# A four-layer gated cross-attention kernel: the turned context comes from memory, blocks run by row, and no gather ends it

## The diff under test

The host passes a second array, `ctx_turned`, in which the context is already turned. Both pipelines load both layouts of each batch, and their transposes, copies and the two PSUM tiles for them are gone; in the first one both loads are issued from the queue of SyncE instead of ScalarE's. The planning, the loading and the blocks of layer 2 become one stage: blocks are worked through by row (the first 128 rows of each of the eight experts, then the next), each expert's weights have a semaphore of their own, and the first eight blocks wait for one expert's weights at a time. The folding of the weights of layer 3 moves into this stage. `acc` stays in SBUF and the second pipeline copies its rows from there. That pipeline writes a first version of the output (the one for tokens beyond the capacity), scatters with each row its place, factor and residual, and loads the first weights of the third experts; its last routing groups are 2, 1 and 1 batches instead of 4. The third experts scale, add the residual and scatter each tile of 112 rows straight into the output; the gather stage is gone. The lists of both pipelines are written anew for all five engines.

```diff
--- before.py
+++ after.py
+ROW3 = 2 * D + 2
...
 def a0_sync(sync, h, a, k, W, L, scratch):
     b = h.batch
     yield
+    wait_past(sync, h, 'c2_attended', DEPTH)
+    wait_past(sync, h, 'a0_scores', TURNED)
+    sync.dma_start(L['ctx'][:, h.lane, :, 0:D], a['ctx_1024'][b].rearrange("(c p) d -> p c d", p=SC)
+                   ).then_inc(h.sem(f'ctx_in{b % TURNED}'), 16)
+    yield
+    wait_past(sync, h, 'c2_scores', TURNED)
+    sync.dma_start(L['ctxT'][:, b % TURNED, :, :], a['ctx_turned'][b].rearrange("(c p) n -> p c n", p=P)
+                   ).then_inc(h.sem(f'ctx_in{b % TURNED}'), 16)
+    yield
     wait_past(sync, h, 'm2_base', DEPTH)
     sync.dma_start(L['x'][:, h.lane, :], a['x'][b]).then_inc(h.sem(f'x_in{h.lane}'), 16)
     wait_past(sync, h, 'mask16', 2)
...
+def both_landed(h):
+    return h.sem(f'ctx_in{h.batch % TURNED}'), 32 * (h.batch // TURNED + 1)
 def a0_tensor(pe, h, a, k, W, L, scratch):
     ps, ctx = L['ps_a0'], L['ctx'][:, h.lane, :, :]
-    for c in range(KD):
-        yield
-        if c:
-            pe.wait_ge(*h.at('ctx_copied', 0))
-        else:
-            pe.wait_ge(*h.landed('ctx_in'))
-            wait_past(pe, h, 'a0_x', 1)
-        for j in range(NSC):
-            t = pe.transpose(ps[:, j * SC:(j + 1) * SC], ctx[:, j, c * P:(c + 1) * P], k['ident'][0:SC, 0:SC])
-        t.then_inc(h.sem('ctx_turned'), 1)
     yield
     pe.wait_ge(*h.at('a0_normed'))
-    pe.wait_ge(*h.at('ctx_copied', 1))
+    wait_past(pe, h, 'a0_x', 1)
     turn_tile(pe, h, k, ps, own(L, h, 'a0_xh'), 'a0_turned')
     yield
     pe.wait_ge(*h.at('a0_hT'))
     pe.wait_ge(*h.at('mask16'))
+    pe.wait_ge(*both_landed(h))
     scores_of(pe, h, ps, own(L, h, 'a0_hT'), L['ctxT'][:, h.batch % TURNED, :, :], stop=False)
     pe.matmul(ps[0:T, 0:S_CTX], W['minus_big'][:, :], own(L, h, 'mask16'), start=False, stop=True
               ).then_inc(h.sem('a0_scores'), 1)
 def a0_scalar(s, h, a, k, W, L, scratch):
     ps = L['ps_a0']
-    yield
-    wait_past(s, h, 'c2_attended', DEPTH)
-    s.dma_start(L['ctx'][:, h.lane, :, 0:D], a['ctx_1024'][h.batch].rearrange("(c p) d -> p c d", p=SC)
-                ).then_inc(h.sem(f'ctx_in{h.lane}'), 16)
-    for c in range(KD):
-        yield
-        if c == 0:
-            wait_past(s, h, 'c2_scores', TURNED)
-        copy_tile(s, h, h.at('ctx_turned', c), L['ctxT'][:, h.batch % TURNED, c, :], ps[:, 0:S_CTX], 'ctx_copied')
     yield
     copy_tile(s, h, h.at('a0_turned'), own(L, h, 'a0_hT'), ps[:, 0:KD * T], 'a0_hT', scale=D ** -0.5)
...
 FIRST_ORDER = {
     'sync':
...
+        'a0.1 a0.5 a0.4 a0.3*2 a0.5 a0.0*3 a0.1 a0.4 a0.2 a0.1 a0.2*2 a0.3 a0.6 a0.4 a0.5 c1.0*2 c1.1*2 '
...
-def phase_plan_two(nc, a, k, scratch, K2, prefetch):
...
+def phase_experts_two(nc, a, k, scratch, acc, F):
...
+                def load_weights_of(e):
+                    sync.dma_start(w_fc[:, e, :, :], a['L2_ffn_w_fc'][e].rearrange("(c p) n -> p c n", p=P)
+                                   ).then_inc(m.sem(f'fc_in{e}'), 16)
+                    sync.dma_start(w_out[:, e, :, :], a['L2_ffn_w_fcproj'][e].rearrange("(c p) n -> p c n", p=P)
+                                   ).then_inc(m.sem(f'out_in{e}'), 16)
+                def load_rows(j):
                     if j >= RING:
                         sync.wait_ge(m.sem('added'), j - RING + 1)
...
+                for name, src in (('Wq3', 'L3_xattn_Wq'), ('Wk3', 'L3_xattn_Wk')):
+                    sync.dma_start(raw[name][:, :, :], a[src].rearrange("(c p) n -> p c n", p=P)
+                                   ).then_inc(m.sem('raw_in'), 16)
+                load_weights_of(0)
+                sync.wait_ge(m.sem('planned'), 3)
+                for group in (B // TOGETHER - 2, B // TOGETHER - 1):
+                    sync.wait_ge(*sent(k, group))
+                sync.wait_ge(m.sem('tail_zeroed'), 16 * E)
+                sync.wait_ge(k['zeroed'], 16 * (B + 1))
+                load_rows(0)
+                load_rows(1)
+                sync.dma_start(b_out[:, :, :], a['L2_ffn_b_fcproj'].partition_broadcast(P)).then_inc(m.sem('b_out_in'), 16)
+                sync.dma_start(acc[:, 0:EARLY_ROWS, :], base[:, 0:EARLY_ROWS, :]).then_inc(m.sem('acc_in0'), 16)
+                for e in range(1, E):
+                    load_weights_of(e)
+                    if e + 1 < RING:
+                        load_rows(e + 1)
+                sync.dma_start(acc[:, EARLY_ROWS:NJ, :], base[:, EARLY_ROWS:NJ, :]).then_inc(m.sem('acc_in1'), 16)
+                for j in range(RING, NBLK):
+                    load_rows(j)
...
+                def output(j):
+                    if j < E:
+                        pe.wait_ge(m.sem(f'out_in{j}'), 16)
+                        w = lambda f: w_out[:, j, f, :]
+                    else:
+                        e = pe.value_load(expert_i[0:1, j:j + 1], min_val=0, max_val=E - 1)
+                        w = lambda f: w_out[:, bass.ds(e, 1), f, :].rearrange("p o n -> p (o n)")
...
                 def pick(j):
-                    e = v.value_load(K2['expert'][0:1, j:j + 1], min_val=0, max_val=E - 1)
+                    if j < E:
+                        e, w = j, w_fc[:, j, :, :]
+                        b = b_fcT[:, j, :]
+                        v.wait_ge(m.sem(f'fc_in{j}'), 16)
+                    else:
+                        e = v.value_load(expert_i[0:1, j:j + 1], min_val=0, max_val=E - 1)
+                        w = w_fc[:, bass.ds(e, 1), :, :].rearrange("p o c n -> p (o c) n")
+                        b = b_fcT[:, bass.ds(e, 1), :].rearrange("p o n -> p (o n)")
...
-                v.wait_ge(X['fc_in'], 16 * E)
+                v.wait_ge(m.sem('planned'), 3)
                 of = {}
-                for j in range(2):
-                    of[j] = pick(j)
-                    copy_x(j)
-                v.wait_ge(X['acc_in'], 16)
+                of[0] = pick(0)
+                copy_x(0)
+                fold_products()
+                of[1] = pick(1)
+                fold_columns()
+                copy_x(1)
+                v.wait_ge(m.sem('b_out_in'), 16)
+                v.wait_ge(m.sem('acc_in0'), 16)
                 for j in range(NBLK):
                     if j + 2 < NBLK:
                         of[j + 2] = pick(j + 2)
                         copy_x(j + 2)
+                    if j == E + EARLY_ROWS - 1:
+                        v.wait_ge(m.sem('acc_in1'), 16)
                     add(j, of.pop(j))
+                    if j >= 16:
+                        prepare(j - 16)
...
-def phase_combine_two(nc, k, scratch, acc):
...
 def t3_sync(sync, h, a, k, W, L, scratch):
     b = h.batch
     yield
     wait_past(sync, h, 'q3_normed', FOUR_DEPTH)
-    sync.dma_start(L['x'][:, b, :], scratch['x3'][b * T:(b + 1) * T, :]).then_inc(h.sem(f'x_in{h.lane}'), 16)
+    for lo, hi, p, j in pieces_of(b):
+        sync.dma_start(x4_of(L, b)[lo:hi, :], L['acc'][p:p + hi - lo, j, :]).then_inc(h.sem(f'x_in{h.lane}'), 16)
     wait_past(sync, h, 'e3_attended', FOUR_DEPTH)
     sync.dma_start(L['ctx'][:, h.lane, :, :], a['ctx_1024'][b].rearrange("(c p) d -> p c d", p=SC)
                    ).then_inc(h.sem(f'ctx_in{h.lane}'), 16)
-def t3_tensor(pe, h, a, k, W, L, scratch):
-    for c in range(KD):
-        yield
-        if c == 0:
-            pe.wait_ge(*h.landed('ctx_in'))
-        if h.batch >= 1:
-            pe.wait_ge(h.sem('ctx_copied'), KD * (h.batch - 1) + c + 1)
-        for j in range(NSC):
-            t = pe.transpose(L['ps_t3'][c][:, j * SC:(j + 1) * SC], L['ctx'][:, h.lane, j, c * P:(c + 1) * P],
-                             k['ident'][0:SC, 0:SC])
-        t.then_inc(h.sem('ctx_turned'), 1)
-def t3_scalar(s, h, a, k, W, L, scratch):
-    for c in range(KD):
-        yield
-        wait_past(s, h, 'e3_scores', FOUR_TURNED)
-        copy_tile(s, h, h.at('ctx_turned', c), own(L, h, 'ctxT')[:, c, :], L['ps_t3'][c][:, 0:S_CTX], 'ctx_copied')
+    wait_past(sync, h, 'e3_scores', FOUR_TURNED)
+    sync.dma_start(L['ctxT'][:, b % FOUR_TURNED, :, :], a['ctx_turned'][b].rearrange("(c p) n -> p c n", p=P)
+                   ).then_inc(h.sem(f'ctxT_in{b % FOUR_TURNED}'), 16)
+    if b in (16, 18, 20, 22):
+        e = (b - 16) // 4
+        if b % 4 == 0:
+            load_w1(sync, a, L['experts'], e)
+        else:
+            load_w2(sync, a, L['experts'], e)
...
 def o3_sync(sync, h, a, k, W, L, scratch):
     b = h.batch
     yield
-    sync.wait_ge(*h.at('o3_normed'))
-    sync.dma_start(scratch['moe_y3'][E * CAP + b * T:E * CAP + (b + 1) * T, :], L['u'][:, b, :]
-                   ).then_inc(h.sem('u_out'), 16)
+    sync.wait_ge(*h.at('o3_final'))
+    sync.dma_start(L['out'][b], own(L, h, 'o3_final')).then_inc(h.sem(f'final_out{h.par}'), 16)
...
-GROUPS = ((0, 8), (8, 16), (16, 24), (24, 28), (28, 32))
+GROUPS = ((0, 8), (8, 16), (16, 24), (24, 28), (28, 30), (30, 31), (31, 32))
...
         gp.indirect_dma_start(scratch['moe_x3'], bass.IndirectOffsetOnAxis(ap=L['index'][:, b:b + 1], axis=0),
```

(213 more changed lines are left out.)

375 lines of the change are left out of this document (142 added, 233 removed), and 647 rows, old and new, of tables (FIRST_ORDER, FOURTH_ORDER).

## The program it belongs to

```python
x, ctx_1024 = ...            # (32, 112, 256), (32, 375, 256)
# layer 0: attention without weights; SiLU-gated FFN, int weights, hidden 768
# layer 1: attention with Wq, Wk, Wv, Wo; ternary-weight FFN, hidden 1024
# layer 2: attention with one W; self-attention, then 8 experts, each token
#          to its best 2 of 8, out += expert(x) * probability
# layer 3: masked attention with Wq, Wk, Wv; 8 experts of capacity 560, each
#          token to its best 1; ReLU between W1 (256x1024) and W2 (1024x256);
#          a token beyond the capacity keeps its normed row
```

## Where the time went without the edit

| what | before |
|---|---|
| time, median of 3 (lowest to highest) | 2602.38 us (2601.17 to 2603.23) |
| profiled execution: its time, its span | 2606.46 us, 2604.7 us |
| TensorE matmul busy | 2230.3 us, 86% of the span |
| VectorE, ScalarE, GpSimd busy | 1485.8, 989.6, 566.8 us (57%, 38%, 22%) |
| moved by DMA | 142.96 MB, mean 55 GB/s |

### One profiled run, no edit

The page is one execution under the profiler, slowest core; times in us unless marked ns, Lnnn a source line. Parts: engine busy times, 40 slices in busy tenths (PEclk is TensorE's granted clock), DMA queues, the critical chain, the costliest instruction groups (busy, mean ns, idle before and its releaser), DMA issues. The chain is left out here.

```text
span 2604.7 us, 42278 instructions
## 1 busy us (share of the span) xinstructions
PE 2230.3 (86%) x14997; PEld 1874.3 (72%) x14997; DVE 1485.8 (57%) x3948; ACT 989.6 (38%) x2549; POOL 566.8 (22%) x986
## 2 busy tenths in 40 slices
PE   2889999999989999999973099999993999699992
PEld 2677777777878777777752099999993877577781
DVE  3368788888888888888853044444442455411102
ACT  0245465555455455645531033333331544211110
POOL 0122323242423433324221100000001343300004
PEclk9999999999999999999975599999996999899996
DMA  5000001010100101001001900000004222243314
GB/s 172 24 8 26 27 17 50 24 42 28 35 28 26 40 28 44 22 22 34 20 23 35 349 15 20 20 19 20 19 9 135 85 92 81 65 134 101 100 34 122
DMA packets 127950, 142.96 MB, mean 55 GB/s; under 512 B 22160, under 2 KB 117808, under 8 KB 127616
## 3 DMA queue, kind: packets, MB, share of 16 engines
q1 hardware_dynamic: 103520, 109.37, 13.6%
q0 software_dynamic: 6528, 15.84, 2.0%
q10 hardware_dynamic: 17696, 15.05, 1.9%
HBM read 100.40 MB, written 39.81 MB: 54 GB/s over the span
## 5 line engine op out<-in xcount | busy, mean ns | idle before, releaser
L1885 ACT ACTIVATE experts_moe_hiddenT<-experts_moe_h_ps,experts_moe_bias 128x128 f32<-128x128 f32 x504 | 143.7, 368 | 305.9 <-PE experts_moe_h_ps L1843 301.2
L1843 PEld LDWEIGHTS experts_moe_h_ps<-experts_moe_xT,experts_moe_w_now 128*128 128x128 f32 x2016 | 237.7, 194 | 7.4 <-DVE experts_moe_xT L1897 4.2
L1843 PE MATMUL experts_moe_h_ps<-experts_moe_xT,experts_moe_w_now 128*128 128x128 f32 x2016 | 238.3, 277 | 3.6 <-DVE experts_moe_xT L1897 3.6
L1855 PE MATMUL experts_moe_o_ps<-weights_w_out,experts_moe_hiddenT 128*128 x1008 | 227.8, 379 | 0.0
L1855 PEld LDWEIGHTS experts_moe_o_ps<-weights_w_out,experts_moe_hiddenT 128*128 128x128 f32 x1008 | 186.7, 190 | 22.8
L2550 PE MATMUL experts_o_ps<-experts_w,experts_hT 128*112 128x256 f32 x640 | 139.5, 379 | 0.0
L2568 ACT ACTIVATE experts_hT<-experts_h_ps 128x224 f32<-128x224 f32 (+1 forms) x128 | 51.7, 404 | 227.3 <-PE experts_h_ps L2538 227.3
L2550 PEld LDWEIGHTS experts_o_ps<-experts_w,experts_hT 128*112 128x112 f32 x640 | 112.7, 177 | 24.3
L2538 PE MATMUL experts_h_ps<-experts_xT,experts_w 128*128 128x224 f32 (+1 forms) x512 | 124.1, 404 | 0.0
L798 PE MATMUL one_ps_s<-one_s_keys,one_s_qT 128*112 128x448 f32 x256 | 122.8, 561 | 0.0
L2538 PEld LDWEIGHTS experts_h_ps<-experts_xT,experts_w 128*128 128x128 f32 x512 | 98.1, 192 | 25.2 <-issue 1.5
(11 more groups left out here) (427 smaller groups left out, 5365.4 us busy)
## 6 DMA issues: line engine op xcount, KB each, us to landing
experts_w<-in_L_ffn_W_dram SPq DMA_DIRECT2D x16, 1024.0 KB, 6.2
one_ctx<-in_ctx_dram ACTq DMA_DIRECT2D x32, 375.0 KB
four_ctx<-in_ctx_dram SPq DMA_DIRECT2D x32, 375.0 KB
weights_w_fc<-in_L_ffn_w_fc_dram SPq DMA_DIRECT2D x8, 1024.0 KB, 13.9
weights_w_out<-in_L_ffn_w_fcproj_dram SPq DMA_DIRECT2D x8, 1024.0 KB, 12.5
experts_moe_rows<-scratch_moe_x SPq DMA_DIRECT2D x63, 129.5 KB, 2.1
scratch_moe_x<-all_zeros SPq DMA_DIRECT2D x32, 140.0 KB
experts_rows<-scratch_moe_x SPq DMA_DIRECT2D x8, 560.0 KB, 8.8
```

The costliest lines, as they stand in the source:

```text
L1843: mm = pe.matmul(h_ps[use % 4][:, f % 4 * P:(f % 4 + 1) * P], w_now[:, j % 2, c, f * P:(f + 1) * P], xT[:, j % 2, c * P:(c + 1) * P], star ...
L1855: mm = pe.matmul(o_ps[j % 2][:, 0:D], hT[:, j % 2, f * P:(f + 1) * P], w_out[:, bass.ds(e, 1), f, :].rearrange("p o n -> p (o n)"), start= ...
L1885: s.activation(hT[:, j % 2, f * P:(f + 1) * P], h_ps[use % 4][:, f % 4 * P:(f % 4 + 1) * P], ACT.Gelu_apprx_tanh, bias=bias[:, j % 2, f:f ...
```

## Measured

The kernel needs nearly the same time, 0.46% more.

The changed kernel takes 2620.02 us (median of 8 executions, 2609.76 to 2624.57) against 2605.52 us (8 executions, 2601.17 to 2615.81) of the kernel before, run beside it on the same chip: a ratio of 1.0046 with a 95% interval of 1.0024 to 1.0068. It is slower by 0.46%, where 2438 us was forecast. The execution profiled took 2620.74 us, with a span of 2618.9 us.

A forecast was written before the change was run, and what follows sets the result against it. TensorE was taken to bound both pipelines. Savings of 28 + 26 + 44 + 16 + 4 + 46 = 164 us from 2602 us gave 2438 us, 8 times in 10 between 2400 and 2475 us.

The forecast's parts named there:

- First pipeline: forecast 28 us faster: First pipeline: removing its 32.7 us of transposes, all on the limiting engine TensorE, was to save 28 us.
- booked as eating some 5 us of a gain: Start of the first pipeline: eight context loads ahead of the first `x` eat some of the transposes' 32.7 us, leaving 28.
- Boundary and second pipeline: forecast 46 us faster: Second pipeline's transposes 26 us, `acc` kept and weights folded earlier 16, prefetched weights and smaller last groups 4.
- subtract 5 us for contention: Second pipeline: 5 us taken off the transposes' 31 for added DMA traffic, leaving 26.
- well above half: Second pipeline: second context layout, wider scattered rows and weights raise its DMA share of 0.25 well above half.
- Gap and blocks: forecast 44 us faster: 72 us gap before the blocks: 2 MB of weights needed first, not 16; some 25 us stay, minus 44.
- loading hides behind the blocks once they run: Blocks: an expert's 2.1 MB load in 6.4 us, less than a block's 7.3 us, so loading hides.
- The end: forecast 46 us: Gather at the end: of its 51 us only the last tile's scatter remains, minus 46 us.
- The named way to slower: Rewritten lists fit badly, first pipeline's TensorE share falls 0.90 to 0.77, 183 us more, near 2650 us; slower: chance 0.04.

## Review

### Why the prediction was wrong

**The main cause.** The change lightened TensorE but put more work on the sync engine's queue, which issues in the order of a fixed list, in an order that held the loads back: eight context loads stood ahead of the first `x`, and later five stores in a row, each waiting for its batch, ahead of the next loads. Two edits of that order alone each give back more than the 14.5 us by which the kernel got slower. With the loads of the second pipeline listed ahead of the stores the kernel took 2580.8 us instead of 2620.0, and that stretch 37.9 us less; with `x` of the first two batches issued first, and the contexts behind it in the order of the batches, it took 2600.2 us, and the first pipeline 19.0 us less. They were not run together. They show why the kernel got slower, and are some 57 of the 178 us between the 164 us forecast as gained and the 14.5 us lost. With the first pipeline's old form put back it took 2575.6 us.

**First pipeline: forecast 28 us faster, measured 54.9 us slower.** The failed step is that 32.7 us of transposes, all on the limiting engine, were booked as 28 us of time. With the second layout loaded and the transposes gone, but the lists as before (contexts issued by ScalarE, `x` ahead of the second layout on the sync queue), the stage ended at 1424.1 us and the kernel took 2580.1 us; with the whole old form, the transposes on TensorE included, 1424.5 us and 2575.6 us. TensorE's busy time differed by 17.9 us (1215.9 against 1233.7) and became idle time. It was not the loads' traffic: with 26 of the 32 loads left out the stage ended at 1432.1 us and the kernel took 2579.6 us.

A part was the ring of seven `x` slots: the list issues the next `x` only when a batch has left its slot, and VectorE waited 15.7 us for it; with an eighth slot, and `x` and its mask issued one batch earlier, the stage ended at 1412.4 us and the kernel took 2563.1 us. With the whole old form VectorE waited 13.6 us for `x` as well, and the eighth slot was not tried there, so these 12 us are not all the transposes' gain; against the kernel before, which waited 6.0 us for `x` and ended the stage at 1418.3 us, 5.9 of the 28 us are gained. What holds the rest was not separated.

The Trainium skill, in "Perfetto Trace Analysis", section "Identifying the Most-Contended Engine", says that matmul busy share does not measure how close TensorE is to its limit, and to judge by the share of weight loads and by the arithmetic done. This trace agrees: the matmul share before was 0.90, that of weight loads 0.72 (996 of 1383 us), and 17.9 us of matmul time could go without a gain that shows.

The loss has two parts, which the sum that ends the first batch tells apart: it came at 239.6 us before and at 267.7 us after, 28.1 us later, and the other 26.8 us were lost between it and the end. The eight context loads ahead of the first `x`, booked as eating some 5 us of a gain, made the start late: the first matmul on `x` came at 80.5 us, before at 67.7 us. With `x` first it came at 56.4 us, the first batch's sum 22.5 us earlier (245.2 us) and the end of the stage 19.0 us earlier, so a delay in the fill of this pipeline lasts to its end. In the steady part the new lists take 38.3 us a batch against 37.4 before and 37.5 with the old lists and the same loads. VectorE waited for `x` as long with either (16.1 and 15.7 us), and no wait of TensorE there ends on a context load, so the trace points to the engines' lists; but the run with the old lists also had the context loads back on ScalarE's queue, and no run tells the order of the engines and the choice of the queue apart.

**Boundary and second pipeline: forecast 46 us faster, measured 26.0 us slower.** The failed step was to subtract 5 us for contention from the transposes' 31 us and nothing for the order of the queue. The DMA share came to 0.46, less than the "well above half" that was feared; what cost the time was the loads' place in the queue. Five stores in a row, each waiting for its batch, twice kept every load from being issued (25.4 and 27.9 us); VectorE waited 106.8 us for `x` against 42.9 us before, and in the window from 2129 to 2169 us TensorE worked 16.6 of 40 us. With the same bytes and the loads listed ahead, the stretch took 309.3 instead of 347.2 us, 11.9 us better than before the change, and the waits fell to 64.9 us. The other 34 us of the forecast were not traced further; the waits for `x` that are left, more than before the change, may be the traffic or the engines' lists.

**Gap and blocks: forecast 44 us faster, measured 22.5.** The gap shrank by 47.0 us, but the blocks grew by 24.5. The step that failed is that loading hides behind the blocks once they run: TensorE waited for no weights, but for rows. The rows of the sixth block stood behind every expert's weights and the rest of `acc` on the one queue: their load was issued at 1545.0 us, some 20 us after their slot had come free, landed 14.7 us later, and TensorE waited 17.0 us for them until 1559.7 us. Its mean granted clock from 1504 to 1570 us was 0.78, and from there to the end of the blocks it was busy all the time at 1.00. This is read from the trace; no run changed that order.

**The end: forecast 46 us, measured 44.1.** Right: each tile is scattered as it is finished, and only the last scatter is left.

**The named way to slower** was close to what happened: rewritten lists that do not fit the real durations, with TensorE's share of the first pipeline falling from 0.90 to 0.77 and a time of 2650 us. The share fell to 0.87 (1242 of 1428 us), and the second pipeline, which this rival left out, lost time in the same way. Its chance of 0.04 was far too small: the two pipelines, whose lists were rewritten, missed their forecasts by 83 and 72 us, and the end, which has no such list, met its own.

### What to carry to other kernels

When engines and queues work through fixed lists, taking work off the busiest engine shortens a stage only if the lists and the rings of buffers let the next work come earlier; look at what each wait in the stage ends on before booking busy time as time. When more loads go to one in-order queue, walk its list for each entry that waits (a store of a result, a load into a slot in use) and ask what stands behind it, at the start of a stage above all. A delay in the fill of a pipeline can be paid at its end: of 22.5 us saved at the first batch's end here, 19.0 were left after 32 batches. And before a gain is credited to the work taken away, run the same remedy (here a further buffer slot) on the kernel that still does that work.

### What was not expected of the hardware

Taking 192 matmuls of 32.7 us out of the first pipeline left TensorE's busy time where it was: 1242.2 us for 8,656 matmuls against 1238.9 us for 8,848, so 143.5 ns of busy time each where the ones that stayed had taken (1238.9 - 32.7) / 8,656 = 139.3 ns. The mean granted clock of the two windows, 0.95 and 0.96, is about 1% apart and does not make up these 3%; the rest was not explained. Where TensorE waited more, its granted clock was lower as well: in the second pipeline's window from 2129 to 2169 us, with 16.6 us of work in 40, the mean was 0.65, so mostly the lower of its two levels (1.2 and 2.4 GHz), after waits for `x`, where the window from 2089 to 2129 us, with 38.1 us of work, had 0.96.

```profile
2089.00:2129.00 40.00, 38.10 (x268) 32.20 (x267) 22.04 (x82) 14.22 (x48) 15.25 (x24) 0.96 0.42 124
2129.00:2169.00 40.00, 16.62 (x83) 12.88 (x82) 11.52 (x38) 5.44 (x18) 10.20 (x22) 0.65 0.74 201
```

Nor was it expected that 26 loads of 375 KB beside the first pipeline would cost nothing: with most of them left out the DMA share there was 0.12 instead of 0.15, and the kernel's time the same (2579.6 against 2580.1 us).
